# The middle stage of a two-item transformer kernel: the second item's rounding, product and norm are put ahead of the first item's values, factors and rotations

**Trace summary.** One profiled execution on the slowest core, in us unless ns is written; L12 is line 12 of the kernel. 1 busy time (PEld: TensorE's weight loads), 2 busy tenths in 40 slices (PEclk: granted clock), 3 DMA queues, 4 the chain that ended last, 5 costly groups with the idle time before them and its releaser, 6 DMA issues. The chain is left out here.

```text
span 981.1 us, 22361 instructions; the slowest of 8 cores (965.8 to 981.1 us)
## 1 busy us (share of the span) xinstructions
PE 832.5 (85%) x8460; PEld 348.1 (35%) x8460; DVE 709.7 (72%) x1698; ACT 638.8 (65%) x817; POOL 462.5 (47%) x538
## 2 busy tenths in 40 slices
PE   3885689999999999999986584869999999998852
PEld 1552333333333333333223442323333444332441
DVE  3756878888888787888656868497778788872297
ACT  1355789999999999999882233324556665666411
POOL 7236858787878787876683101380111122122100
PEclk9997789999999999999999776657889999998876
DMA  6689894594846464540505304214216312302211
GB/s 167 48 221 216 177 141 84 96 128 103 130 105 104 76 104 82 86 92 12 143 6 142 84 1 108 76 26 124 36 23 155 56 34 27 54 15 62 60 42 44
DMA packets 70650, 85.63 MB, mean 87 GB/s; under 512 B 22914, under 2 KB 43442, under 8 KB 70319
## 3 DMA queue, kind: packets, MB, share of 16 engines
q1 hardware_dynamic: 66383, 80.54, 42.0%
q10 hardware_dynamic: 3664, 3.41, 1.3%
q0 software_dynamic: 496, 0.26, 0.1%
HBM read 60.82 MB, written 22.09 MB: 84 GB/s over the span
## 5 line engine op out<-in xcount | busy, mean ns | idle before, releaser
L1387 POOL TENSOR_TENSOR Anear<-Agates,tabs 128x484 f32<-128x484 f32 (+2 forms) x256 | 240.0, 941 | 85.5 <-DVE Asc L1553 80.7
L1460 ACT ACTIVATE Aprob<-Asc 128x1024 f32<-128x1024 f32 x256 | 260.9, 1020 | 8.3 <-DVE Asc L1553 7.1
L1553 DVE TENSOR_TENSOR Asc<-Asc,Anear 128x484 f32<-128x484 f32 (+2 forms) x256 | 156.2, 610 | 85.9 <-PE Asc L1618 84.7
L1460 ACT ACTIVATE Cprob<-Csc 128x1024 f32<-128x1024 f32 (+4 forms) x176 | 150.1, 871 | 89.6 <-PE Csc L1610 89.3
L1751 PE MATMUL Aop<-Aprob,values 128*17 128x256 f32 (+2 forms) x2048 | 158.6, 385 | 3.0 <-ACT Aprob L1460 1.3
L1491 DVE CUSTOM_DVE_ANT_0 Aabove<-Amp,Aabove 128x512 f32<-128x512 f32 x230 | 157.1, 683 | 3.5 <-PE Amp L1627 2.4
L1437 ACT ACTIVATE Aabove<-Amp 128x512 f32<-128x512 f32 x230 | 137.5, 598 | 23.7 <-PE Amp L1627 11.1
L1356 POOL TENSOR_SCALAR_AFFINE_SELECT Cprob<-Cprob 128x512 f32<-128x512 f32 x64 | 40.6, 634 | 210.3 <-ACT Cprob L1460 210.3
L1503 DVE TENSOR_REDUCE Cmx<-Cmp 128x1 f32<-128x512 f32 (+2 forms) x164 | 108.0, 686 | 30.2 <-PE Cmp L1708 14.8
L1618 PE MATMUL Asc<-AQA,AKA 115*128 115x512 bf16 (+9 forms) x440 | 97.5, 325 | 4.5 <-ACT Aprob L1460 4.5
L1751 PE MATMUL Cop<-Cprob,next_v 128*17 128x128 f32 (+1 forms) x1728 | 97.6, 326 | 1.5 <-POOL Cprob L1356 1.1
(11 more groups left out here) (282 smaller groups left out, 1221.1 us busy)
## 6 DMA issues: line engine op xcount, KB each, us to landing
Agates<-gate SPq DMA_DIRECT2D x16, 1024.0 KB, 8.7
AQA<-q SPq DMA_DIRECT2D x35, 128.0 KB
o<-group_out SPq DMA_DIRECT2D x64, 64.0 KB, 2.1
tabs<-skew SPq DMA_DIRECT2D x32, 121.0 KB, 5.5
AKA<-k SPq DMA_DIRECT2D x30, 128.0 KB
CQA<-q SPq DMA_DIRECT2D x30, 128.0 KB
q<-parts SPq DMA_DIRECT2D x4, 768.0 KB, 4.5
k<-parts SPq DMA_DIRECT2D x4, 768.0 KB, 9.5
```

Of the source, the lines that this page charges most:

```text
L1387: pool.tensor_tensor(near[:, u % 2, 0:hi - lo], gates[:, g, lo:hi], tabs[:, hg * G + g, place], ALU.mult).then_inc(s_prod, 1)
L1460: act.activation(prob[:, j % 2, heads[0]:heads[-1] + 1, lo:], score_view(u, heads, lo), ACT.Exp).then_inc(s_exp, 1)
L1553: vec.tensor_tensor(sc[:, u % 2, lo:hi], sc[:, u % 2, lo:hi], near[:, u % 2, 0:hi - lo], ALU.add).then_inc(s_near, 1)
```

**Starting point.**

| what | value |
|---|---|
| time of the kernel, median of 3 runs | 981.1 us (978.5 to 982.6) |
| the profiled execution: its own time | 983.03 us |
| its span on the slowest core (core 5), which all rows below are from | 981.1 us |
| busy share of the span: TensorE, VectorE, ScalarE, GpSimd | 85%, 72%, 65%, 47% |
| stage M on core 5 | from 522.1 to the block end at 633.5 us |
| first item's key latents copied by ScalarE | 576.80 to 577.82 us |
| second item's y rounded by ScalarE | 580.76 to 582.93 us |
| first item's rotation of part 0 starts | 586.51 us |
| last of the six loads of C's first keys issued | 628.3 us |
| granted TensorE clock in 561 to 577, 590 to 604, 604 to 619 us | 0.62, 0.60, 0.73 |

**Computes.**

```python
x = x + attn_a(layernorm(x))          # 16 heads, relative position bias
x = x + ffn(layernorm(x), rhs)        # per-token int8 rounding, one 256x256 product
x = x + attn_b(layernorm(x))          # causal, low rank, rotated
x = x + ffn(layernorm(x), rhs)

# attn_b
q = (x @ Wqa @ Wqb).reshape(b, s, H, D)          # 64 query latents, 16 heads
kv = (x @ Wkva @ Wkvb).reshape(b, s, KVH, D, 2)  # 32 key/value latents, 4 heads
k, v = kv[..., 0], kv[..., 1]
q, k = rope(q), rope(k)
```

**Change tried.** In M alone, the order of work on TensorE, VectorE, ScalarE and the store queue is changed. VectorE does the second item's second residual and second norm before all of the first item's rotations. ScalarE rounds the second item before it copies the first item's values, and normalises, copies the turned h2 and the latents of the second item among the first item's splits. TensorE turns the second item's rounded values ahead of `project_v(0)`, does the ffn product ahead of `factors(0, 0)`, and the second item's turn and latents ahead of `factors(0, 1)`. The latents get a buffer for each item; the room comes from `hT`, which now also serves as the second item's `oT`.

```diff
@@ -1843,8 +1842,9 @@
             wkv = sb("wkv", [3 * KVL, KVH * D], F32)
             h2 = sb("h2", [P, NT, E], F32)
             hT = sb("hT", [P, KE, N], F32)
-            latq = sb("latq", [2 * QL, N], F32)
-            latkv = sb("latkv", [3 * KVL, N], F32)
+            latq = [sb(f"latq{n}", [2 * QL, N], F32) for n in range(B)]
+            latkv = [sb(f"latkv{n}", [3 * KVL, N], F32) for n in range(B)]
+        oT = (shared.item, hT if following else sb("last_item", [P, KE, N], F32))
         ps = ctx.enter_context(nc.psum_tensor(tag + "ps", [P, 4, N], F32))
         halves = (range(NT // 2), range(NT // 2, NT))
 
@@ -2021,11 +2021,10 @@
                 rest_of.store(sp)
                 load_last()
                 store(0)
+                store(1)
                 if following:
                     store_qkv(sp, 0, 0)
                     load_queries()
-                store(1)
-                if following:
                     store_qkv(sp, 0, 1)
                     store_qkv(sp, 0, 2)
                     load_keys()
@@ -2193,13 +2192,12 @@
                 quantised(1)
                 clamp_operand(1, 0)
                 clamp_operand(1, 1)
+                second_residual(1)
                 if following:
+                    second_norm(1)
                     v.wait_ge(w_in, 16 * n_weights)
                     rotate(0, 0)
                     left_over(0, 0)
-                second_residual(1)
-                if following:
-                    second_norm(1)
                     rotate(0, 1)
                     left_over(0, 1)
                     rotate(0, 2)
@@ -2238,9 +2236,9 @@
 
                 def copy_latents(b):
                     act.wait_ge(s_latq_mm, b + 1)
-                    act.activation(latq[:], ps[:, PAIR[b], :], ACT.Copy).then_inc(s_latq, 1)
+                    act.activation(latq[b][:], ps[:, PAIR[b], :], ACT.Copy).then_inc(s_latq, 1)
                     act.wait_ge(s_latkv_mm, b + 1)
-                    act.activation(latkv[:], ps[0:3 * KVL, PAIR[b] + 1, :], ACT.Copy).then_inc(s_latkv, 1)
+                    act.activation(latkv[b][:], ps[0:3 * KVL, PAIR[b] + 1, :], ACT.Copy).then_inc(s_latkv, 1)
 
 
                 def high_part(b, j):
@@ -2299,20 +2297,20 @@
                 normalise_last(h, x1, 0, 1, s_shift, s_norm_b)
                 if following:
                     copy_latents(0)
-                    copy_v(0)
                 rounded(1)
                 if following:
-                    high_part(0, 0)
-                    middle_part(0, 0)
+                    copy_v(0)
                     deviation(1, 1, s_aggr2, s_sd2)
                     act.wait_ge(s_tr, KE)
                     normalise_last(h2, xo, 1, 1, s_shift2, s_norm2_b)
                     copy_turned(1)
+                    high_part(0, 0)
+                    copy_latents(1)
+                    middle_part(0, 0)
                     high_part(0, 1)
                     middle_part(0, 1)
                     high_part(0, 2)
                     middle_part(0, 2)
-                    copy_latents(1)
                     copy_v(1)
                     copy_factors(1)
                     copy_factors(2)
@@ -2407,11 +2405,11 @@
                         for m in range(2):
                             if j < 2:
                                 rows = slice(m * QL, (m + 1) * QL)
-                                i = pe.matmul(ps[:, pa + m, cols], wqb[rows, j * P:(j + 1) * P], latq[rows, cols],
+                                i = pe.matmul(ps[:, pa + m, cols], wqb[rows, j * P:(j + 1) * P], latq[b][rows, cols],
                                               start=True, stop=True)
                             else:
                                 rows = slice(m * KVL, (m + 1) * KVL)
-                                i = pe.matmul(ps[0:KVH * D, pa + m, cols], wkv[rows, :], latkv[rows, cols],
+                                i = pe.matmul(ps[0:KVH * D, pa + m, cols], wkv[rows, :], latkv[b][rows, cols],
                                               start=True, stop=True)
                     i.then_inc(s_rot_mm, 1)
 
@@ -2419,7 +2417,7 @@
                 def project_v(b):
                     pe.wait_ge(s_latkv, b + 1)
                     for t in range(NT):
-                        i = pe.matmul(v_out(b)[:, t, :], latkv[2 * KVL:, t * P:(t + 1) * P], wkv[2 * KVL:, :],
+                        i = pe.matmul(v_out(b)[:, t, :], latkv[b][2 * KVL:, t * P:(t + 1) * P], wkv[2 * KVL:, :],
                                       start=True, stop=True, skip_group_check=True)
                     i.then_inc(s_v, 1)
 
@@ -2436,18 +2434,19 @@
                 if following:
                     turn_h2(0)
                     latents(0)
+                turn_operand(1)
+                if following:
                     project_v(0)
-                    factors(0, 0)
-                turn_operand(1)
                 ffn(1, 0)
                 ffn(1, 1)
                 if following:
+                    factors(0, 0)
+                    turn_h2(1)
+                    latents(1)
                     factors(0, 1)
-                    turn_h2(1)
+                    project_v(1)
                     factors(0, 2)
-                    latents(1)
                     factors(1, 0)
-                    project_v(1)
                     factors(1, 1)
                     factors(1, 2)
     if following:
```

More of the change, by code:

```diff
@@ L1817, in middle_and_tail @@
         iselb = shared.iselb
-        oT = (shared.item, sb("last_item", [P, KE, N], F32))
         inv_sums = (shared.inv_sums, shared.inv_sums_last)
```

**Forecast.** No engine is full where the change acts; two strands run to M's end. The first item's key store comes 8.3 us later, less 3.2 us of slack gives 5.1: 981.1 + 5.1 = 986.2 us, 80% range 980.5 to 990.5.

**After the run.** New time over old: 1.0046, so close to no change.

The changed kernel takes 983.2 us (median of 20 runs), the kernel before 978.8 us (median of 20 runs, taken alongside). The ratio is 1.0046, 95% interval 1.0031 to 1.0061: slower by 4.5 us. The medians are over all runs; the ratio is that of the fast runs alone, since in some runs of either kernel the cores of a die had a lower granted clock and the kernel took up to 8% longer.

A forecast was written before the change was run, and what follows sets the result against it.

The forecast's parts named there:

- What the block end waits for: End of stage M: the first item's strand, through key store and reload, uses up its slack and ends the block 5.1 us later.
- The second item's lead: Stage M: second residual starts near 584.5 instead of 592.38, so the turn of h2 moves from 604.38 to about 596.5.
- the forecast sum: End of stage M: key store 8.3 us later, less 3.2 us of slack, ends the block 5.1 us later.
- The prediction's rival: End of M: the second item's strand alone sets it, 7.9 us lead comes through, about 973 us; faster by over 0.5%: 0.06.
- its first condition: End of stage M: the keys' reload overlaps more than thought, letting the 7.9 us lead through.
- Its second condition: First item in stage M: part 1 gets its factors early, letting the 7.9 us lead through.
- The delay of the first item: Stage M: part 1 waits on TensorE behind the second item's latents; its rotation 10 us later, key store 8.3 us later.
- The slack: Block end of M: the store queue waited 3.2 us for the others, taken off the first item's 8.3 us delay.
- its starting point: Whole kernel: the forecast added 5.1 us to a time before of 981.1 us.
- Nothing in C or T changes: Stages C and T: no change there, so the block end's 5.1 us passes whole into the kernel's time.
- The chances: Whole kernel: faster by over 0.5%, 0.06; within 0.5%, 0.42; slower by over 0.5%, 0.52.

**Why the prediction was right in direction and a little high in size.**

The main cause of the measured outcome, 4.5 us more (ratio 1.0046): the change puts the first item's factors for part 1 on TensorE, and the split of its parts on ScalarE, behind the latents of the second item. The first item's rotations and splits, and the store and reload of its keys, hang on that chain, and the middle stage can't end before the reload has landed. The second item's own factors wait for rotations and splits of the first item, so its strand came late as well: its last copy ended 2.7 us later than before, and the stage 3.3 us. With only this late part of the new order (the latents and their copy ahead) put into the kernel before, the middle stage took 117.6 us, against 109.4 with only the storage of the change; with the factors of parts 1 and 2 and the splits of parts 0 and 1 moved back ahead in the changed kernel, it took 105.7 us instead of 112.6, and the time fell from 1.0046 to 0.9973 of before. The storage alone gave 1.0010 (0.9990 to 1.0029) and left the stage as it was.

Point by point:

- **What the block end waits for.** The prediction said that the keys' reload would become the last thing to arrive, and the queue's slack there would be used up. Shown: that wait fell from a median of 4.2 us to 0.2 on every core, with the reload's landing (1.3 to 1.5 us) just ahead of it. The sum closes: key store 7.3 us later, less 4.0 of slack, is 3.3, and the stage went from 109.3 to 112.6 us.
- **The second item's lead.** Forecast 7.9 us at the turn of h2, measured 7.7. It never came through to the end of the stage, since the second item's first factors wait for a rotation of the first item (both use the first item's pair of PSUM banks) and its second ones for a copy behind the first item's splits. ScalarE's last copy ends 2.7 us later than before, where about 2.3 was forecast (635.5 against 633.25), and only 0.9 us ahead of the start of C. It hides behind the reload as forecast, but barely: the forecast sum left 3.1 us between the two. The prediction's rival was that this strand alone sets the end, the lead of 7.9 us comes through and the time is about 973 us. It did not come, and its first condition, a reload that overlaps more, could not have brought it: in the kernel before this strand ended 0.3 us ahead of C, so with its last copy 2.7 us later the stage would have been 2.7 us longer even with a reload that cost nothing. The prediction's own 635.5 us for that copy says the same. Its second condition, part 1 getting its factors early, was run: with the splits moved ahead as well the time fell to 0.9973 of before, some 2.6 us and not 8.
- **The delay of the first item.** Forecast 10 us at the rotation of part 1, measured 9.3 in the median; 8.3 forecast at the key store, measured 7.3. The latents took 9.2 us (5.62 and 3.60 on the slowest core) where 10.4, or perhaps 1.5 less, had been carried over from the first item's, and the factors behind them 1.99 where 2.4 had been.
- **The slack, the term that was mis-sized.** The forecast took off the delay the 3.2 us that the store queue had waited at the block end on the one core it had rows of. That is the smallest of the eight cores, whose median is 4.2 us (3.2 to 5.0). With 7.3 and 4.0 in place of 8.3 and 3.2 the same sum gives 3.3 us instead of 5.1. The measured 4.5 us (3.0 to 6.0 by the interval) holds both; the 1.2 us between 3.3 and 4.5 are not explained. The forecast of 986.2 us lies 3.0 us above the measured 983.2, and most of that is its starting point: it added to 981.1 us, the median of three runs, where twenty runs gave 978.8.
- **The rest of the kernel.** "Nothing in C or T changes" fits what the traces show: stage C took 278.9 us in the changed kernel and 279.0 to 279.3 in the four kernels run with a part of the change. The profiled execution of before had 284.7 us there, which is why its span is no shorter than that of the changed kernel, although it belongs to the faster kernel. That goes with the clock and not with the kernel: from 634 to 694 us of it the granted clock was 0.66 to 0.68 of full on six of its cores, which took 284.3 to 288.3 us for C, and 0.80 and 0.78 on the other two, which took 279.0 and 279.9; with the storage alone it was 0.74 to 0.80 on all eight.
- **The chances.** The price came out just below the bound of 0.5%, on the side that was given the smaller of the two large chances (0.42 against 0.52). The sum of 5.1 us stood just above that bound, and the sum with the measured slack and delay, 3.3 us, stands below it; the interval of the measured ratio, 0.31 to 0.61%, holds the bound itself.

The Trainium skill, page "Trainium Architecture — The Big Picture", section "What this means for kernel authors", says that engines run as independent processors and one holds another up only through a semaphore. The traces agree: VectorE's 8.96 us of idle time ahead of the rotation of part 1 (changed kernel, slowest core) ended with a semaphore from TensorE. What delayed the factors on TensorE was not an operand. Their latents had been copied since 576.6 us, and the bank they wait for was free from about 600.5 us; they stood behind 9.2 us of other work in TensorE's own list.

**What to carry to other kernels.**

When two strands share in-order engines and meet at a barrier, read for each of them how long it waits at the barrier, on every core and not only on the slowest, before one is given precedence: the one that gives way may lose no more than that wait for free (here 4.2 us; it was asked for 7.3). Then follow the strand that is put ahead to the barrier as well: here its lead of 7.7 us was lost in waits for the other strand, and it arrived 2.7 us later than before. A change of order can hold a good half and a bad half; here the kernel with the second item's rounding, product and norm forward, and the first item's factors and splits kept ahead of its latents, was about 3.7 us faster in the stage than the old order, and putting the latents ahead of them cost about 7. A short piece on which a long chain of other engines hangs (2.0 us of factors) belongs ahead of a long piece (9.2 us of latents), and the order has to be right on every engine that the chain passes: with part 1's factors moved ahead on TensorE alone the stage took 1.4 us less (3.4 counted from the start of the second item's turn), with part 2's factors and the splits on ScalarE moved ahead too 6.9 less (7.3).

**What the runs showed of the hardware that was not expected.**

The 2.7 us of factors put ahead of the latents cost the latents nothing. On the changed kernel's slowest core 13.9 us pass from the start of the second item's turn to the end of its latents (599.13 to 613.04); with the factors between the two it is 13.3 (596.64 to 609.94) in the kernel with that one line moved, and 13.4 (598.00 to 611.35) in the one in which ScalarE's splits were put ahead as well. TensorE waits 1.21 us there for the copies of the turned h2 when the factors don't fill the gap, and the first eight matmuls of the latents run at another clock: 5.62 us after that gap, and 3.70 us behind the factors, with no gap. The granted clock shows it. During the turn it is 0.50 of full in both kernels. In the changed kernel it stays at 0.50 through the gap and the first 2.5 us of the latents and is 1.00 from 609.4 us on; with the factors and the splits put ahead it is 0.72 during the factors (601.6 to 604.2) and 1.00 during those eight matmuls. The changed kernel's slowest core, then that of the kernel with the factors and the splits put ahead (length of the stretch, busy time of each engine, PEclk, DMA share, GB/s):

```profile
591.00:604.00 13.00, 4.39 (x21) 3.32 (x17) 10.14 (x27) 4.58 (x8) 0.00 (x0) 0.63 0.23 81
604.00:617.00 13.00, 12.88 (x40) 6.04 (x40) 3.22 (x3) 3.77 (x4) 1.88 (x1) 0.85 0.00 0
617.00:640.00 23.00, 14.71 (x37) 4.46 (x38) 13.19 (x13) 9.12 (x8) 5.20 (x4) 0.53 0.55 130
```

```profile
604.00:617.00 13.00, 11.61 (x44) 5.43 (x44) 10.05 (x8) 5.10 (x6) 4.26 (x2) 0.99 0.50 114
```

In 604 to 617 us, the stretch of the latents in both, the clock is 0.85 of full in the one and 0.99 in the other. In 617 to 640 us of the changed kernel, where TensorE works in pieces between waits, it is 0.53, and there the same eight matmuls of factors take 3.79 us that took 1.99 us at 612.97. The two lengths belong to the two levels of the clock, 1.2 and 2.4 GHz. The Trainium skill, page "TensorE: Matmul & The Clock Gate", section "Part 1: The HAM clock gate (the "warmup" mystery)", says that the slow level is the default and activity releases it; the trace agrees: the clock is 0.50 when the turn begins after 7.41 us of idle time and 1.00 in the second half of the latents, and the factors take 3.79 against 1.99 us.

A second one: the sum over 64 rows of part 2 on VectorE takes 2.06 to 2.08 us where GpSimd's subtraction of 2.12 us (bf16 output) runs beside it for its first 1.0 us, 1.60 us where the two meet for 0.5 us (seven cores with the storage alone), and 1.22 us with the factors and the splits put ahead, where GpSimd had ended by then (623.26 and 615.64 in the timelines). So VectorE gets little done while the two overlap. The order of the strands decides whether these two meet.
